# New order of work in the mixers of an eight-core decoder, and query scores ahead of the first key pass in its last two attentions

### What is the reference?

```python
x = layernorm(x + mlstm(x, ...))              # "a": 8 heads, gates by a scan over 256 tokens
x = layernorm(x + xattn(x, ctx, ctx, mask))   # "b": 16 heads of 8, masked softmax
x = layernorm(x + soft_moe(x, phi, W, b))     # "c": softmax over the batches, and over 2048 slots
x = layernorm(x + attn_wide(x, Wc, Wo))       # "d": 16 heads of 8 keys, 64 values each
x = layernorm(x + xattn_causal(x, ctx))       # "e": 16 heads of 8, causal
x = layernorm(x + ffn(x))                     # "f"
```

### What was edited?

PLACES is written anew: every operation of every batch gets another number, and with it in many cases another bank. The operations themselves, the waits between them and the number of batches are the same. In the order of GpSimd, for one, `b.residual` of batch 0 moves from 86 to 209 and `a.split0` of batch 3 from 85 to 65; the two later mask operations of VectorE move from 42 and 43 to 109 and 112.

In d and e, the pass by query of unit n + 2 is issued ahead of the pass by key of unit n for n = 0 too. A wait of the pass by key for its maxima is added behind its score products; the one ahead of them stays, but for the first unit of e. Attention e takes the maxima of the full tile first, and its half-size unit 0 goes to another bank (O). The projections of the context in d move up by one unit. The counts of identity products change.

```diff
-    "a.split0": (3, 18, 63, 85, 123, 180, 202, 257,), "a.gates2": (4, 48, 68, 110, 150, 218, 288, 348,),
...
-    "a.turn0": (66, 104, 125, 165, 222, 256, 323, 371,), "a.result0": (76, 108, 127, 176, 229, 266, 332, 376,),
-    "a.apply0": (80, 118, 133, 215, 240, 269, 357, 390,), "b.residual0": (86, 367, 406, 430, 460, 461, 497, 498,),
...
+    "a.split0": (0, 25, 54, 65, 102, 169, 217, 278,), "g.x0": (1,), "a.send0": (2, 61, 130, 143, 239, 280, 350, 371,),
...
+    "b.residual0": (209, 370, 402, 427, 428, 487, 488, 499,), "b.key2": (214, 252, 311, 372, 398, 437, 468, 490,),
...
-AWAKE_MOE, AWAKE_NORM, AWAKE_STACK, AWAKE_END = 6, 2, 3, {"d": 6, "e": 10}
+AWAKE_MOE, AWAKE_NORM, AWAKE_TURN, AWAKE_STACK, AWAKE_END = 6, 4, 2, 1, {"d": 6, "e": 10}
...
+    first_units = (0, 1) if wide else (1, 0)
...
+    def first_bank(u):
+
+        return O[:, 0, :] if causal and u == 0 else Sc[:, u, :]
...
-            dve.wait_ge(max_full, u + 1)
-            src = Sc[:, min(u, 1), :].rearrange("p (f x) -> p f x", f=2)[:, :, 0:2 * keys]
+            dve.wait_ge(max_full, (first_units.index(u) if u < TT else u) + 1)
+            bank = first_bank(u) if u < TT else Sc[:, 1, :]
+            src = bank.rearrange("p (f x) -> p f x", f=2)[:, :, 0:2 * keys]
...
-        for u in range(2):
+        for u in first_units:
             maximum(u)
...
         mm.then_inc(x_turned, 1)
+        keep_awake(pe, AWAKE_TURN, Sc[:, 1, 512:1024])
         pe.wait_ge(xT_done, 1)
...
+        def at_half(u, half):
+
+            return half * first_bank(u).shape[-1] // 2
...
+                at = at_half(u, half)
+                mm = pe.matmul(first_bank(u)[:, at:at + 2 * keys], z[:, 0, u * P:(u + 1) * P],
+                               masked[:, half, :, 0:keys], start=at % 512 == 0, stop=not causal, skip_group_check=True)
...
-            pe.wait_ge(max_done, TT * g + TT)
+            if wide or n:
+                pe.wait_ge(max_done, TT * g + TT)
             if 0 < n < UNITS - 1:
                 pe.wait_ge(exp_done, n)
...
+            pe.wait_ge(max_done, TT * g + TT)
             for half in range(2):
                 for c in range(2):
...
         else:
+            keep_awake(pe, AWAKE_TURN, Sc[:, 1, 512:1024])
             pe.wait_ge(z_done, NZ)
-            first_maxima(0)
-            first_maxima(1)
+            for u in first_units:
+                first_maxima(u)
...
-            if n == 0:
-                by_key(0)
-                by_query(2)
-            else:
-                if n + 2 < UNITS:
-                    by_query(n + 2)
-                by_key(n)
-            if n == 1 and wide:
+            if n + 2 < UNITS:
+                by_query(n + 2)
+            by_key(n)
+            if n == 0 and wide:
                 pe.wait_ge(v_done, NV)
                 context.project_k(pe, A[:, 0, :])
```

More of the change, by code:

```diff
@@ L2112, in first_maxima @@
                 pe.wait_ge(masked_done, (2 if wide else 1) * (half + 1))
-                mm = pe.matmul(Sc[:, u, 512 * half:512 * half + 2 * keys], z[:, 0, u * P:(u + 1) * P],
-                               masked[:, half, :, 0:keys], start=True, stop=not causal, skip_group_check=True)
+                at = at_half(u, half)
+                mm = pe.matmul(first_bank(u)[:, at:at + 2 * keys], z[:, 0, u * P:(u + 1) * P],
+                               masked[:, half, :, 0:keys], start=at % 512 == 0, stop=not causal, skip_group_check=True)
             if causal:
                 for half in range(2):
-                    dst = Sc[:, u, 512 * half:512 * half + 2 * keys].rearrange("p (c k) -> p c k", c=2)
+                    at = at_half(u, half)
+                    dst = first_bank(u)[:, at:at + 2 * keys].rearrange("p (c k) -> p c k", c=2)
                     mm = pe.matmul(dst[:, :, keys - P:keys], identb[:, :], held["causal_q"][:, u],
```

### What did one profiled run look like?

One profiled execution on the slowest core, in us unless ns is written; L12 is line 12 of the kernel. 1 busy time (PEld: TensorE's weight loads), 2 busy tenths in 40 slices (PEclk: granted clock), 3 DMA queues, 4 the chain that ended last, 5 costly groups with the idle time before them and its releaser, 6 DMA issues. The chain is left out here.

```text
span 451.9 us, 10038 instructions; the slowest of 8 cores (444.5 to 451.9 us)
## 1 busy us (share of the span) xinstructions
PE 390.9 (86%) x3514; PEld 239.0 (53%) x3514; DVE 345.0 (76%) x1010; ACT 237.7 (53%) x481; POOL 187.1 (41%) x271
## 2 busy tenths in 40 slices
PE   3773775789999989999999889999998988998884
PEld 1441543333545445444344578888886754664443
DVE  5565764889898999998884359999999867756453
ACT  2258672658877786667667624444444404532341
POOL 4425644473244523031202149999999620401001
PEclk9856885969999999999999999999999989999998
DMA  6976638844362312220300054112211102101000
GB/s 152 216 157 141 161 89 127 167 104 109 95 141 67 99 26 60 62 80 9 95 3 25 1 147 121 48 50 55 60 52 47 37 12 71 36 1 35 1 1 12
DMA packets 46481, 33.60 MB, mean 74 GB/s; under 512 B 6840, under 2 KB 42570, under 8 KB 46304
## 3 DMA queue, kind: packets, MB, share of 16 engines
q1 hardware_dynamic: 44064, 31.95, 29.5%
q10 hardware_dynamic: 2368, 1.02, 1.0%
HBM read 21.08 MB, written 0.26 MB: 47 GB/s over the span
## 5 line engine op out<-in xcount | busy, mean ns | idle before, releaser
L1302 DVE CUSTOM_DVE_ANT_0 m_masked<-tail_banks,m_maskq 128x256 bf16<-128x256 f32 x192 | 68.7, 420 | 5.2 <-PE tail_banks L1453 4.6
L1174 ACT ACTIVATE m_E<-tail_banks 128x1024 f32<-128x1024 f32 x64 | 62.1, 1021 | 16.5 <-PE tail_banks L1487 16.2
L587 PE MATMUL tail_banks<-held_c_phi,xT 128*128 128x128 f32 x512 | 62.7, 275 | 0.4 <-PEq L884 0.4
L587 PEld LDWEIGHTS tail_banks<-held_c_phi,xT 128*128 128x128 f32 x512 | 61.1, 192 | 3.1 <-issue 0.6
L365 ACT ACTIVATE c_E<-tail_banks 128x1024 f32<-128x1024 f32 x32 | 32.7, 1023 | 48.8 <-PE tail_banks L473 46.8
L1118 ACT ACTIVATE m_W<-m_W,m_bs 128x128 f32<-128x128 f32 (+1 forms) x128 | 46.3, 444 | 9.0 <-POOL m_W L1024 4.7
L327 POOL TENSOR_TENSOR c_half_sum<-c_E 128x512 f32<-128x512 f32 x32 | 40.6, 1268 | 5.5 <-ACT c_E L365 3.1
L404 DVE TENSOR_REDUCE c_M<-tail_banks 128x128 bf16<-128x1024 f32 x32 | 37.6, 1174 | 2.7 <-PE tail_banks L587 2.6
L1487 PE MATMUL tail_banks<-m_maskk,held_identb 128*128 128x512 bf16 x128 | 38.8, 384 | 0.0
L1500 PE MATMUL tail_banks<-m_E,m_bV 128*32 128x256 f32 x512 | 33.2, 384 | 0.4 <-DVE m_mx L1302 0.3
L383 DVE RECIPROCAL c_Rz<-c_Zs 128x128 f32<-128x128 f32 x32 | 30.1, 940 | 1.2 <-POOL c_Zs L329 1.2
(11 more groups left out here) (314 smaller groups left out, 793.8 us busy)
## 6 DMA issues: line engine op xcount, KB each, us to landing
m_W<-gates_g_dram SPq DMA_DIRECT2D x28, 256.0 KB, 6.2
c_We<-in_c_W SPq DMA_DIRECT2D x16, 256.0 KB, 2.7
m_bq<-m_bparts SPq DMA_DIRECT2D x48, 64.0 KB
m_bk<-m_bparts SPq DMA_DIRECT2D x48, 64.0 KB
m_aq<-m_aparts SPq DMA_DIRECT2D x48, 32.0 KB, 2.9
m_ak<-m_aparts SPq DMA_DIRECT2D x42, 32.0 KB, 2.4
xT<-in_xT SPq DMA_DIRECT2D x4, 256.0 KB, 6.4
x_all<-in_x SPq DMA_DIRECT2D x1, 1024.0 KB, 12.1
```

Of the source, the lines that this page charges most:

```text
L587: return pe.matmul(self.L[u % 3][:, b * P:(b + 1) * P], xT[:, b, tt * P:(tt + 1) * P], phi[:, c * P:(c + 1) * P], start=b % 4 == 0, stop=T ...
L1174: act.activation(E[:, (2 * g + kt) % 4, :, :], Sc[:, i, :].rearrange("p (j q) -> p j q", j=GJ), ACT.Exp, scale=SCALE).then_inc(pair_free[i ...
L1302: ins = dve.tensor_tensor_reduce(masked[:, at, c, :], src[:, c * S:(c + 1) * S], maskq[:, qt], 1.0, -3e38, ALU.add, ALU.max, mx[:, qt, col ...
```

### How long did it take before?

| what | value |
|---|---|
| time, median of three (lowest, highest) | 452.25 us (450.84, 452.58) |
| profiled execution, its time / its span | 453.76 us / 451.9 us |
| spans of the eight cores | 444.5 to 451.9 us |
| TensorE busy (share) | 390.9 us (86%) |
| VectorE busy | 345.0 us (76%) |
| ScalarE busy | 237.7 us (53%) |
| GpSimd busy | 187.1 us (41%) |

### What happened to the run time?

Faster: a run takes 1.3% less time than it did.

The changed kernel takes 447.68 us (median of five, 445.35 to 452.55) against 452.25 us before. The ratio is 0.9868, 95% interval [0.9834, 0.9901], so it is 1.0 to 1.7% faster. The execution of 452.55 us was a slow one, in which one die ran longer at a lower clock, and the ratio is taken from the others. The predicted 447.5 us lies 0.2 us away. The profiled execution took 447.68 us; its cores span 440.1 to 445.9 us, where before they spanned 444.5 to 451.9 us.

What follows compares the result with a forecast made beforehand. The prediction took the mixers from 20 to 100 us as bound by in-order waits, and the last attentions by the chain through the query pass and its maximum. 452.25 - 2.0 (mixers) - 2.8 (tail) = 447.5 us, range 440.5 to 453.5.

Steps and rivals of the forecast that it cites:

- The mixers: Mixers, 20 to 100 us: the new order closes part of TensorE's 25.5 us of idle time, an estimated 2 us off.
- no engine was fuller than TensorE: Mixers, 20 to 100 us: TensorE is busy 54.5 of 80 us and no other engine is fuller; in-order waits bind.
- The order of transfers: Mixers: GpSimd's 22.5 us wait for gate rows is a transfer's time, which a hardly changed queue order will not shorten.
- The last attentions: Attentions d and e: unit 2's maximum runs beside the key pass, about 1.0 us less in d, 0.7 to 1.0 in e.
- The clock: 370 to 374 us: extra identity products may keep up a clock of 0.58 and 0.57; at most 1.7 us, 1.0 counted.
- The way in which the time could have ended higher: Mixers' first 100 us: late-partner waits add idle, 5 us lost against 2.8 gained, 454.5 us; slower by over 0.5%: 0.14.

### Why was the prediction right?

**The mixers: 2 us off the idle time of TensorE, and no work removed.** Right, and somewhat low. With the new order of the mixers alone the kernel took 448.6 us against 451.5 us (ratio 0.9938 [0.9908, 0.9967]), and the mean span of the eight cores (from the first to the last instruction of each) fell by 2.9 us. The forecast read it as a twelfth of the 25.5 us in which TensorE was idle between 20 and 100 us. The profiles confirm the place and narrow it: nothing changed from 20 to 60 us (26.5 us busy before, 26.3 after, mean of the cores), and from 60 to 100 us TensorE was busy for 31.1 us instead of 27.9. The granted clock rose there from 0.86 to 0.91 on the mean of the cores, as the forecast expected; what that gave is not separated from the rest. One reading of the forecast held only for the core it was taken from: that no engine was fuller than TensorE. From 60 to 100 us VectorE was busy for 29.6 us on the mean of the cores, against 27.9.

Of TensorE's waits from 56 to 100 us, 14.2 us before and 10.6 after on the mean of the cores, the one that shrank most was that of the outputs of mixer a for the weights that VectorE scales: 4.1 us to 0.8 us. These are the waits of core 4 before and then after, from 56 to 100 us (total us, times, longest us):

```profile
PE tail_banks L1372 <- issue: 4.0, 2, 3.5
PE tail_banks L1387 <- DVE m_W L1240: 3.5, 1, 3.5
PE tail_banks L1405 <- DVE m_ahn L1269: 1.6, 1, 1.6
```

```profile
PE tail_banks L1453 <- DVE m_mx L1297: 2.7, 2, 1.6
PE tail_banks L1413 <- ACT m_ahT L1131: 2.2, 2, 1.7
PE tail_banks L1429 <- issue: 1.7, 1, 1.7
PE tail_banks L1372 <- issue: 1.4, 1, 1.4
```

And this is what TensorE did around those outputs (L1387) on the same core, before and then after (start us, us, what, and in brackets the idle time ahead of it):

```profile
66.29 0.61 PE L1437 MATMUL tail_banks<-held_b_wv,m_ctxT 128*128 128x128 f32 x4
70.40 2.79 PE L1387 MATMUL tail_banks<-m_W,m_aV 128*32 128x256 f32 x32 [3.50 <-DVE m_W L1240]
```

```profile
68.66 2.07 PE L1354 MATMUL tail_banks<-m_wvo,xT 128*128 128x256 f32 x4
70.52 1.06 PE L1429 MATMUL tail_banks<-m_ctxT,held_b_wk 128*128 128x256 f32 x2
71.59 1.51 PE L1387 MATMUL tail_banks<-m_W,m_aV 128*32 128x256 f32 x32
```

Before, TensorE stood for 3.5 us at the outputs of a's batch 3, because each engine takes its list in order. After, the values of that batch (L1354, place 114 instead of 95) and the keys of b's batch 1 (L1429, place 115 instead of 111) stand right ahead of the outputs (place 117) and fill that time; before, they had run at 57.6 and 65.8 us. The outputs themselves start little earlier, at 68.6 us instead of 69.7 on the mean of the cores. What the move leaves is room for other work near 57 and 66 us. By the Trainium skill, "Trainium Architecture — The Big Picture", section "Inside one NeuronCore", each engine has its own instruction stream and meets the others only at semaphores; the trace agrees, with that 3.5 us wait.

The wait goes with the order: it was 3.7 and 4.8 us in the two other profiles with the old order, and 0.8 us with the mixers' order alone. But it is not shown to be the seat of the gain. With the first 40 transfers in the old order it was 2.5 us, and the moe began at 256.7 us all the same.

**The order of transfers matters little.** The forecast said that the queue's order hardly changes and won't shorten the wait for the gate rows. That wait, on the slowest core of each profile, went from 22.5 to 13.8 us, and on the mean of the cores from 19.9 to 14.8 us, so it isn't a fixed time of the transfer, as the forecast took it. But it was also 15.4 us in the profile in which only the counts of identity products were changed, so the new order isn't shown to have shortened it. It was right that the gain isn't there: with the new kernel and the first 40 transfers in the old order the kernel took 447.7 us against 451.5 us, and the moe began at 256.7 us (257.6 us in the full change). A loss of about 1 us isn't excluded, as this ratio rests on three executions.

**The last attentions: 1.8 us from the order of the passes.** Right. The forecast was that the maximum of the third unit, taken after the whole first pass by key, would run beside that pass. With everything but the mixers' order the ratio was 0.9948 [0.9917, 0.9979], and the mean span fell by 2.25 +- 0.50 us. In the profiles, d with a full clock shortened from 37.1 to 35.7 us, so 1.4 us where 1.0 was forecast: the maximum runs beside the key pass, and the context projections now follow directly. Attention e shortened from 30.7 to 30.0 us, the lower end of 0.7 to 1.0. With the extra identity products alone, both kept their 37.1 and 30.7 us (e on six of the eight cores), so these 2.1 us come from the order of the passes and what moved with it (the projections in d, the first unit of e). No run changed the order of the passes by itself.

**The clock: 1.0 us from the extra identity products.** This is the term of the sum that was mis-sized. The products alone gave a ratio of 0.9981 [0.9951, 1.0012] and 0.37 +- 0.53 us of mean span. The price was read correctly from the profile of before: at 0.58 and 0.57 of full clock, the level of 1.2 GHz for most of the time, d took 1.7 us longer than at 2.4 GHz. The mistake was to take one profile as the rule. Even there two of the eight cores had kept the full clock, and with the mixers' order alone, which has the old counts of products, all eight kept it.

What the engine did before was the same within 0.01 us in the cores that fell and those that didn't: identity products with one gap of 0.3 us, then 0.96 us of idle ahead of the transposes and 0.54 us behind them. With the mixers' order alone the 0.3 us gap was absent, and no core fell. With the extra products alone the gap was there, the idle was 0.53 and 0.11 us, and no core fell either. So the fall was seen only with the gap and the old counts together; whether the gap decides was not tried.

The Trainium skill, "TensorE: Matmul & The Clock Gate", section "What's actually happening", says that the throttled state is the default and that activity releases it. The trace agrees on the release: on core 7 the granted clock was 0.50 from 371 to 373 us and 1.00 from 374 us on, under steady products.

**The sum and the main cause.** 2.9 us from the order of the mixers and 2.25 us from all the rest make 5.2 us of mean span, against a forecast of 2.0 and 2.8. That the sum came within 0.2 us of the measured median is in part luck: a low first term and a high clock term cancelled. The main cause of the measured 1.3% is idle time of TensorE closed by reordering, at two places. The first is the mixers, where the new table alone brings 2.9 us, and where TensorE was busy for 3.2 us more between 60 and 100 us. The second is the chain from a pass by query to its maximum in d and e, 2.1 us. The way in which the time could have ended higher, an operation waiting for a late partner ahead of one that was ready, occurred in small: TensorE's wait for the turned tile of mixer a (L1413) grew from 0.1 to 2.1 us on the mean of the cores between 56 and 100 us. It was less than the 3.3 us won at the outputs.

**What stays open.** Which moves in the mixers bring the 2.9 us, and whether it is the order or the PSUM banks that the new numbers also give. Keeping the old order for the first 98 places, or behind place 181, left about 1.1 and 1.5 us of it, by runs on another chip and with about 1 us of uncertainty on each. Single moves were not tried.

### What carries over to other kernels?

- Where engines walk fixed lists in order, look for the stretch in which no engine is full, and there for a wait ahead of which other work could stand. Here it was 60 to 100 us, with TensorE at 70%; a new order of the whole stage raised that to 78% and gave 2.9 us of 452.
- When a reduction's result is needed two steps on, issue its input ahead of the present step's own work. This took 1.4 us of 37 in d with no change of work.
- Don't price the clock from one profile of one core. Compare the cores among themselves; if some kept the full clock with the same program, the mean gain is smaller than the price of a fall. The same goes for a wait: GpSimd's wait for the gate rows lay between 15.8 and 24.0 us on the eight cores of one execution.

### What did the runs show that was not expected?

The fall of the clock at the start of d is not fixed by the program: in one execution it fell to half on six of eight cores within the first four products of d, and not on the other two, with the same gaps. On two of the six the very first products already took 1.22 us instead of 0.70.

And a lead at an early landmark was only in part a lead at the end. With the new order of the mixers the row of maxima of b's batch 0 was copied 5.1 us earlier, and the moe began 2.9 us earlier (means of three profiles each). Two tables that mix the old and the new order had this row at 91.2 and 90.1 us, as early as the full new order, and ended with a ratio of 0.9938 and 0.9931 where the full order has 0.9868.
